# Turning the gathered embedding rows into three copies, with the first transfers on three engines, in a factorisation-machine tower

### Which function is being tuned?

```python
def _cin_layer(X0, Xi, W, b):
    H = W.shape[0]
    F0_, Fi = (X0.shape[1], Xi.shape[1])
    Wr = W.reshape(H, F0_, Fi)
    return jnp.einsum('hjk,bjd,bkd->bhd', Wr, X0, Xi) + b[None, :, None]
...
e = jnp.stack([tbl_0[ids[:, 0]], ..., tbl_38[ids[:, 38]]], axis=1)   # 1024 x 39 x 16
Xi = X0 = e
for W, b in [(W0, b0), (W1, b1), (W2, b2)]:                          # 128 outputs each
    Xi = _cin_layer(X0, Xi, W, b)
    res.append(Xi.sum(axis=2))
z = jnp.concatenate(res, axis=1)
h = jnp.concatenate([z, dense_ctx], axis=1)
h = jnp.maximum(h @ W_top1 + b_top1, 0.0)                            # 400 -> 512
h = jnp.maximum(h @ W_top2 + b_top2, 0.0)                            # 512 -> 256
y = h @ W_top3                                                       # 256 -> 1
```

### Which lines change?

The gathered rows `emb` are copied twice more along the free dimension (by ScalarE), so that one turn yields all three copies of the fields on 117 partitions; the second writing of `x0` goes away, and the three transfers for the left copies become one. For the first chunk the left factor is read from `x0` itself, the turned rows are written in two parts (the 32 rows of the first chunk, then the rest between the units), and the first shifted transfers are issued by SyncE, ScalarE and GpSimd. VectorE splits `w1` only once all gathers have landed. The weights of the first top layer move to buffers that come free at the end, and are loaded then. `left`, `shift`, `copy_emb` and `turned_rows` are new functions and stand in the diff in full.

```diff
--- before.py
+++ after.py
@@ -69,6 +69,12 @@
 GATHERS_FIRST = -(-(SLOTS - GATHER_FROM) // GATHER_STEP)
 GATHERS_START = 12
+PART = F // COPIES
+COPY_EMB_AT = TURN_AT[0] - 2
+FIRST_SHIFTS = {"SP": (0, 2, 4, 5, 6), "ACT": (1,), "POOL": (3,)}
+HEAD_ROWS = CHUNK // D
 TOP_STEPS = 2 * (TOP1 // P + TOP2 // P + 1)
@@ -101,19 +107,18 @@
         b2_sb = sb("b2_sb", [P, 1])
...
         b2_d = sb("b2_d", [P, 1])
-        wt1 = sb("wt1", [P, N_CIN, TOP1])
-        wt1_dense = sb("wt1_dense", [DENSE, TOP1])
         wt3 = sb("wt3", [P, TOP2 // P])
...
         ids_cur = sb("ids_cur", [P, F], I32)
-        emb = sb("emb", [P, F * D])
-        x0 = sb("x0", [2 * F, BLOCK_COLS])
+        emb = sb("emb", [P, COPIES * F * D])
+        x0 = sb("x0", [PAIRS, BLOCK_COLS])
         x0_copies = sb("x0_copies", [PAIRS, 2, CHUNK])
...
         x0_t = sb("x0_t", [P, TILES, JPAD])
-        z = sb("z", [PAIRS, Z_RING, CHUNK])
+        z_rows = sb("z", [P, Z_RING, CHUNK])
+        z = z_rows[0:PAIRS]
         z_hi = sb("z_hi", [PAIRS, Z_RING, CHUNK], F32R)
...
         x1_hi = sb("x1_hi", [P, BLOCK_COLS], F32R)
@@ -126,6 +131,9 @@
...
+        wt1 = z_rows[:, 0:N_CIN, :]
+        wt1_dense = x0_shifted[0:DENSE, B // CHUNK, :]
         dense = x0_shifted[0:DENSE, 0:B // CHUNK, :].rearrange("p a n -> p (a n)")
         wt2 = x0_diag[:, 0:TPC].rearrange("p a b j -> p (a b j)")[:, 0:TOP1 // P * TOP2].rearrange(
@@ -157,7 +165,8 @@
         top_in = sem("top_in")
...
         ids_in = sem("ids_in")
-        emb_in = sem("emb_in")
+        emb_in = [sem(f"emb_in{i}") for i in range(COPIES)]
+        emb_copied = sem("emb_copied")
         out_done = sem("out_done")
         w0_folded = sem("w0_folded")
@@ -168,10 +177,12 @@
...
         x0_set = sem("x0_set")
-        x0_twice = sem("x0_twice")
+        x0_head = sem("x0_head")
...
         shifted_in = [sem(f"shifted_in{i}") for i in range(A_RING)]
+        shifted_first = sem("shifted_first")
         x0_turned = sem("x0_turned")
...
         z_set = sem("z_set")
@@ -220,21 +231,29 @@
...
+        def left(k, c):
+            return x0[:, 0:CHUNK] if once(k) and k == 0 and c == 0 else x0_copies[:, c % 2, :]
         def pair_products(eng, k, c, t):
...
             place = (UNITS * c + t) % A_RING
-            fills = UNITS * CHUNKS // A_RING * k + (UNITS * c + t) // A_RING + 1
-            if t == 0:
-                eng.wait_ge(copies_in[c % 2], 16 * COPIES * (2 * k + c // 2 + 1))
+            fills = UNITS * CHUNKS // A_RING * k + (UNITS * c + t) // A_RING + 1 - (place in FIRST_SHIFTS["POOL"])
+            if t == 0 and not (once(n) and n == 0):
+                eng.wait_ge(copies_in[c % 2], 16 * (2 * k + c // 2 + 1))
             if not (once(n) and n == 0):
...
                 eng.wait_ge(z_lo_set, n - Z_RING + 1)
-            eng.wait_ge(shifted_in[place], 16 * COPIES * fills)
-            eng.tensor_tensor(z[:, b, :], x0_shifted[:, place, :], x0_copies[:, c % 2, :], ALU.mult).then_inc(z_set, 1)
+            if once(n) and n in FIRST_SHIFTS["POOL"]:
+                eng.wait_ge(shifted_first, 16 * COPIES)
+            else:
+                eng.wait_ge(shifted_in[place], 16 * COPIES * fills)
+            eng.tensor_tensor(z[:, b, :], x0_shifted[:, place, :], left(k, c), ALU.mult).then_inc(z_set, 1)
         def pair_low_parts(eng, k, c, t):
@@ -248,6 +267,18 @@
             eng.tensor_tensor(z_lo[:, b, :], z[:, b, :], z_hi[:, b, :].bitcast(F32),
...
+        def shift(eng, k, c, t):
+            n = UNITS * (CHUNKS * k + c) + t
+            place = (UNITS * c + t) % A_RING
+            if not (once(n) and n < A_RING):
+                eng.wait_ge(z_set, n - A_RING + 1)
+            signal = shifted_first if once(n) and n in FIRST_SHIFTS["POOL"] else shifted_in[place]
+            for g in range(COPIES):
+                by = min(COPIES * t + g, F // 2)
+                eng.dma_start(x0_shifted[F * g:F * (g + 1), place, :],
+                              x0[by:by + F, CHUNK * c:CHUNK * (c + 1)]).then_inc(signal, 16)
         def pairs(eng, k, c, u):
             t, r = divmod(u - Z_AT, STEP)
@@ -271,13 +302,13 @@
             sp.dma_start(w0_rev_raw, w0_rev).then_inc(w0_in, 16)
...
             sp.dma_start(w2_sb[:, :, :], w2).then_inc(w2_in, 16)
-            for t, d in ((wt1[:, :, :], w_top1), (wt1_dense[:, :], w_top1_dense), (bt1[:, :], b_top1),
-                         (bt2[:, :], b_top2), (wt3[:, :], w_top3)):
+            for t, d in ((bt1[:, :], b_top1), (bt2[:, :], b_top2), (wt3[:, :], w_top3)):
                 sp.dma_start(t, d).then_inc(top_in, 16)
             def next_ids(k):
-                sp.wait_ge(emb_in, 16 * F * k)
+                for part in range(COPIES):
+                    sp.wait_ge(emb_in[part], 16 * PART * k)
                 src = ids[k] if once(k) else ids[bass.ds(k, 1)].rearrange("a p f -> (a p) f")
...
@@ -293,41 +324,29 @@
                     sp.dma_start(x0_diag[rows, TPC * (c % 2):TPC * (c % 2 + 1), r, 0:F],
...
-            def shift(k, c, t):
-
-                n = UNITS * (CHUNKS * k + c) + t
-                place = (UNITS * c + t) % A_RING
-                if not (once(n) and n < A_RING):
-                    sp.wait_ge(z_set, n - A_RING + 1)
-                for g in range(COPIES):
-                    by = min(COPIES * t + g, F // 2)
-                    sp.dma_start(x0_shifted[F * g:F * (g + 1), place, :],
-                                 x0[by:by + F, CHUNK * c:CHUNK * (c + 1)]).then_inc(shifted_in[place], 16)
-
             def chunk_inputs(k, c):
...
                     sp.wait_ge(x0_set, ETR * (k + 1))
-                    sp.dma_start(x0[F:2 * F, :], x0[0:F, :]).then_inc(x0_twice, 16)
                 if not (once(chunk) and chunk < 2):
...
                     sp.wait_ge(z_set, UNITS * (chunk - 1))
-                for g in range(COPIES):
-                    sp.dma_start(x0_copies[F * g:F * (g + 1), c % 2, :],
-                                 x0[0:F, CHUNK * c:CHUNK * (c + 1)]).then_inc(copies_in[c % 2], 16)
-                if c == 0:
-                    sp.wait_ge(x0_twice, 16 * (k + 1))
-                    sp.nop(nofuse=True)
+                sp.dma_start(x0_copies[:, c % 2, :], x0[:, CHUNK * c:CHUNK * (c + 1)]).then_inc(copies_in[c % 2], 16)
                 for t in range(UNITS):
-                    shift(k, c, t)
-                    if t == 2 and not (once(chunk) and chunk == 0):
+                    shift(sp, k, c, t)
+                    if t == 2:
                         diagonal(k if c > 0 else k - 1, (c - 1) % CHUNKS)
             next_ids(1)
+            sp.wait_ge(x0_head, ETR)
+            for t in FIRST_SHIFTS["SP"]:
+                shift(sp, 0, 0, t)
+            sp.dma_start(x0_copies[:, 0, :], x0[:, 0:CHUNK]).then_inc(copies_in[0], 16)
+            sp.wait_ge(x0_set, ETR)
             sp.wait_ge(mask_in, 16 * DIAG_RING)
-            for c in range(CHUNKS):
+            for c in range(1, CHUNKS):
                 chunk_inputs(0, c)
...
             chunk_inputs(1, 0)
@@ -343,6 +362,9 @@
             diagonal(BLOCKS - 1, CHUNKS - 1)
...
             sp.dma_start(dense, dense_t).then_inc(top_in, 16)
+            sp.dma_start(wt1_dense, w_top1_dense).then_inc(top_in, 16)
+            sp.wait_ge(z_lo_set, UNITS * CHUNKS * BLOCKS)
+            sp.dma_start(wt1, w_top1).then_inc(top_in, 16)
             sp.wait_ge(y_done, TILES * BLOCKS - TPC)
...
@@ -355,7 +377,7 @@
             def gather(f):
                 gp.indirect_dma_start(emb[:, D * f:D * f + D], None, tables[f],
-                                      bass.IndirectOffsetOnAxis(ap=ids_cur[:, f:f + 1], axis=0)).then_inc(emb_in, 16)
+                                      bass.IndirectOffsetOnAxis(ap=ids_cur[:, f:f + 1], axis=0)).then_inc(emb_in[f // PART], 16)
             def block_of(k, gathered, prepares, gathers):
@@ -380,6 +402,9 @@
             for f in range(F):
...
+            gp.wait_ge(x0_head, ETR)
+            for t in FIRST_SHIFTS["POOL"]:
+                shift(gp, 0, 0, t)
             gp.wait_ge(emb_turned, ETR)
...
             for f in range(GATHERS_START):
@@ -396,13 +421,26 @@
...
-                    act.wait_ge(copies_in[1], 16 * COPIES * (CHUNKS // 2) * k)
+                    act.wait_ge(copies_in[1], 16 * (CHUNKS // 2) * k)
                     for place in range(A_RING):
-                        act.wait_ge(shifted_in[place], 16 * COPIES * (UNITS * CHUNKS // A_RING) * k)
+                        fills = UNITS * CHUNKS // A_RING * k - (place in FIRST_SHIFTS["POOL"])
+                        act.wait_ge(shifted_in[place], 16 * COPIES * fills)
                 act.wait_ge(emb_turned, ETR * k + r + 1)
-                act.activation(
-                    x0[0:F, :].rearrange("p (b d) -> p d b", d=D)[:, 4 * r:4 * r + 4, :],
-                    turn_bank(k, r)[0:F, :].rearrange("p (d b) -> p d b", d=4), ACT.Copy).then_inc(x0_set, 1)
+                turned_rows(k, r, 0, BLOCK_ROWS).then_inc(x0_set, 1)
+            def copy_emb(k, lo, hi):
```

(43 more changed lines are left out.)

### What does the profiler show before the change?

The page is one execution under the profiler, slowest core; times in us unless marked ns, Lnnn a source line. Parts: engine busy times, 40 slices in busy tenths (PEclk is TensorE's granted clock), DMA queues, the critical chain, the costliest instruction groups (busy, mean ns, idle before and its releaser), DMA issues. The chain is left out here.

```text
span 1369.8 us, 25759 instructions
## 1 busy us (share of the span) xinstructions
PE 1270.4 (93%) x5752; PEld 1005.4 (73%) x5752; DVE 1125.2 (82%) x2774; ACT 1065.2 (78%) x3043; POOL 860.3 (63%) x747
## 2 busy tenths in 40 slices
PE   0169999999999999999999999999999999999999
PEld 0047778887778877787778778787778778887753
DVE  2059989899997999799997989789997999899930
ACT  1138888789887898788887898788887899789831
POOL 7638858775787658774786758774787645454000
PEclk9999999999999999999999999999999999999999
DMA  7133213211321213211321113211321212211000
GB/s 245 22 89 79 60 48 78 63 48 35 83 68 45 52 46 82 57 47 30 88 63 47 49 48 78 59 48 31 85 64 46 54 47 76 58 48 31 16 1 0
DMA packets 75153, 79.21 MB, mean 58 GB/s; under 512 B 37715, under 2 KB 43987, under 8 KB 74462
## 3 DMA queue, kind: packets, MB, share of 16 engines
q1 hardware_dynamic: 65046, 75.48, 19.6%
q0 software_dynamic: 9984, 2.58, 2.2%
HBM read 11.52 MB, written 0.00 MB: 8 GB/s over the span
## 5 line engine op out<-in xcount | busy, mean ns | idle before, releaser
L466 ACT ACTIVATE terms<-ps_t,x_t 128x128 f32<-128x128 f32 x2560 | 870.6, 557 | 138.6 <-PE ps_t L699 74.9
L575 DVE SCALAR_TENSOR_TENSOR dve_sum<-ps_t,x_t,dve_sum 128x128 f32<-128x128 f32 x1920 | 548.5, 344 | 83.6 <-PE ps_t L699 79.1
L697 PE MATMUL ps_t<-w_hi,x_hi 128*128 128x512 f32 (+1 forms) x1280 | 529.1, 413 | 16.0 <-DVE terms L575 7.2
L698 PE MATMUL ps_t<-w_lo,x_hi 128*128 128x512 f32 (+1 forms) x1280 | 499.6, 390 | 0.0
L699 PE MATMUL ps_t<-w_hi,x_lo 128*128 128x512 f32 (+1 forms) x1280 | 499.1, 390 | 0.0
L248 POOL TENSOR_TENSOR z_lo<-z,z_hi 117x512 fp32r<-117x512 f32 x216 | 280.9, 1301 | 297.1 <-ACT z_hi L430 295.2
L550 DVE TENSOR_REDUCE x<-terms 128x64 f32<-128x1408 f32 x256 | 412.0, 1610 | 0.0
L357 POOL DMA_INDIRECT emb<-in_tbl,ids_cur x312 | 306.5, 983 | 76.1 <-issue 53.3
L697 PEld LDWEIGHTS ps_t<-w_hi,x_hi 128*128 128x128 f32 x1280 | 241.8, 189 | 85.5 <-DVE terms L575 22.2
L237 POOL TENSOR_TENSOR z<-x_shifted,x_copies 117x512 f32<-117x512 f32 x215 | 279.5, 1300 | 32.6 <-DMA x_shifted<-x 31.5
L699 PEld LDWEIGHTS ps_t<-w_hi,x_lo 128*128 128x128 f32 x1280 | 241.3, 189 | 52.0
(11 more groups left out here) (54 smaller groups left out, 517.6 us busy)
## 6 DMA issues: line engine op xcount, KB each, us to landing
x_shifted<-x SPq DMA_DIRECT2D x672, 78.0 KB
x_copies<-x SPq DMA_DIRECT2D x96, 78.0 KB
emb<-in_tbl,ids_cur POOLq DMA_INDIRECT x312
x_diag<-x_t SPq DMA_DIRECT2D x256, 9.8 KB
y_sb<-in_w SPq DMA_DIRECT2D x1, 2496.0 KB, 13.3
w_sb<-in_w SPq DMA_DIRECT2D x1, 2496.0 KB, 19.1
x<-x SPq DMA_DIRECT2D x8, 312.0 KB
x_diag<-in_mask SPq DMA_DIRECT2D x8, 160.0 KB, 2.8
```

The costliest lines, as they stand in the source:

```text
L466: ins = act.activation(terms[:, s % 2, :, JB * n + x], ps_t[(BANKS * s + q) % T_RING][:, H * x:H * (x + 1)], ACT.Copy, scale=x0_t[:, s, j: ...
L575: dve.scalar_tensor_tensor(to, t_j, x0_t[:, s, j:j + 1], b1_sb[:, :] if n == 0 else mine, ALU.mult, ALU.add).then_inc(dve_steps, 1)
L697: pe.matmul(ps, x1_hi[:, cols], w1_hi[:, js], start=True, stop=False)
L698: pe.matmul(ps, x1_hi[:, cols], w1_lo[:, js], start=False, stop=False)
```

### What were the times without the change?

| | us |
|---|---|
| time, median of 3 runs (1371.4 to 1372.45) | 1372.21 |
| time of the profiled execution | 1371.61 |
| its span | 1369.8 |
| TensorE matmuls busy | 1270.4 (93%) |
| VectorE busy | 1125.2 (82%) |
| ScalarE busy | 1065.2 (78%) |
| GpSimd busy | 860.3 (63%) |

### Did it help?

About level: a run takes 0.16% more time than it did.

| | before | after |
|---|---|---|
| time, median of 20 runs each | 1372.48 us | 1375.3 us |
| lowest to highest | 1371.4 to 1373.58 | 1370.8 to 1377.48 |
| ratio after/before, 95% interval | | 1.0016 [1.001, 1.0023] |
| span of the profiled execution | 1369.8 us | 1373.9 us |
| mean granted clock in it | 1.000 | 0.994 |

The kernel became slower by 0.16%. Its runs also spread over 6.7 us, where those of before spread over 2.2 us.

A forecast was written before the change was run, and what follows sets the result against it. TensorE was taken to bind from the first main matmul on (160.09 us busy of 163.00), so the gain was sought before it. 1372.2 - 11.7 (earlier start) + 2 (copies in the blocks) = 1362.5 us, range 1358 to 1367 us.

The forecast's parts named there:

- The gain at the start: Before the first main matmul: the main matmuls start about 11.7 us earlier, near 80.4 us instead of 92.09 us.
- The gathers: At the start: with the split of w1 behind them, the 5.82 us gather should last 0.94 us, 4.88 us less.
- The units: Six products after the first: every 2.1 us instead of 2.4 us with three issuing engines, another 2 us gained.
- The late top weights: End of the kernel: the top weights, loaded late, land before the last block ends; no cost charged.
- The first product: At the start: 4.06 us behind the shifts' start as before, so near 62.0 us instead of 71.73 us, 9.7 us earlier.
- The price of the copy: Every later block: ScalarE's copy of about 1.25 us makes TensorE's turn wait; 0.3 us for seven blocks each, 2 us.
- The turn: At the start: with 117 columns loaded it keeps its 3.6 us; no extra time charged in the blocks.
- The other side of the bet: Seven blocks: late bank returns by ScalarE cost TensorE 1.8 us each; about 1373, up to 1376 us; chance of slower 0.03.

### Why was the prediction wrong?

**The main cause.** The gain at the start came nearly as forecast, 9.5 us against 11.7 us, but the blocks lost 13.6 us behind it where 2 us were charged. In every block TensorE now stands about 1.5 us until ScalarE has copied the gathered rows, then runs a turn with 117 loaded columns instead of 39, and in five of seven blocks the clock falls to half for 3.41 us right behind. The wait was charged at 0.3 us per block and cost 0.8 us, the wide turn was charged at nothing in the blocks and cost 1.0 us, and the falls, which were no term, cost 1.5 us each. With the copy merely started three slots earlier, the wait and these falls were gone and the kernel took 1362.6 us, 0.64% less than before the change and some 12 us less than the changed kernel. That this is the forecast 1362.5 us is luck: the wide turn (6.3 us in six blocks, not charged) is still in it, and so is a gain in the blocks of some 7 us that the forecast did not have either.

**What held.** The gathers: with the split of w1 behind them the one of 5.82 us was gone, and the shifts started at 58.25 us (57.9 us forecast). The units then came every 2.0 us (65.18, 67.18, 69.17 us; 2.1 us forecast), since each waits for product, high part and low part. The late top weights and the single transfer of the left copies together cost nothing: with wait and wide turn left out the kernel took 1355.1 us.

**The first product, mis-sized by 3 us.** It was put 4.06 us behind the first issue, the distance of before, and came 6.93 us behind it (58.25 to 65.18 us). Three engines now issue at once, and each transfer takes longer to issue: 1.32 us each on ScalarE's queue (three in 3.96 us) and 0.98 us on SyncE's (15 in 14.69 us), where SyncE alone had issued 21 in 16.48 us, 0.78 us each. But the first unit's three issues end only 0.5 us later than in the old pace (2.8 us behind the first issue, not 2.3 us); the rest lies between the last of them and the product, 4.1 us instead of 1.7 us. Probably these data shared the way with transfers of units that are needed later; no run tried it. Faster units gave back a part.

**The price of the copy, mis-sized.** I charged 0.3 us per block, because TensorE waited there before anyway (0.9 us for ScalarE's copy of the turned rows). The copy takes 1.25 us and was put two slots before the turn, but ScalarE came to it only when TensorE had issued its last matmul before the turn: that one starts at 469.63 us, the copy at 470.11 us. The distance in the program was eaten by the lag between the engines. Alone, this wait cost 5.5 us over seven blocks, 0.8 us each: it stood in for the old wait of 0.9 us instead of adding to it.

**The turn, whose cost was read in the wrong place.** I took it from the start, where 16 transposes with 39 columns take 3.6 us, and the wide ones take 3.73 us there indeed: either way one starts 213 ns behind the other. But the start runs at half clock, although the profile of before gives 1.00 for it: a matmul of 512 columns takes 0.63 us there and 0.39 us from 97 us on. In the blocks each weight load of 117 columns takes 292 ns instead of 144 ns, so that the transposes start 200 ns apart instead of 107 ns, and four take 0.87 to 1.04 us instead of 0.60 to 0.63 us. Alone the wide turn cost 6.3 us in the six blocks in which it was tried, 1.0 us each. The Trainium skill, TensorE: Matmul & The Clock Gate, section LDWEIGHTS (loading the stationary operand), has the load grow with the columns, at columns/1.2 ns; as an estimate that is 98 ns for 117 columns. The trace agrees that it grows with them and has it three times as long.

**The clock, which was no term at all.** It was at 1.00 in all blocks of the kernel before, and I did not ask what would bring it down. Before each of the five falls TensorE stood 1.5 us and ran four transposes with wide loads. In the profiled executions with the wait alone (1360.5 us) or the wide turn alone (1361.4 us) no turn was followed by a fall; with both the cost exceeded the sum of the two by 7.4 us, and five falls of 1.5 us each are 7.6 us. The 20 runs of the changed kernel fit: the two whose mean clock is 0.998 took 1371.3 and 1371.7 us, the six whose mean clock is 0.993 or 0.994 took 1375.1 to 1375.7 us. In the other twelve the mean is about 0.01 lower, presumably because their record also holds a start at half clock (the one profiled execution with a mean of 0.990, without the copy, has 0.51 from 60 to 88 us and 1.00 from 88 us on). Among them too the time rises as the clock falls, from 1370.8 us at 0.989 to 1377.2 and 1377.5 us at 0.983. So the number of falls varies from run to run, and with it the time: that is the spread of 6.7 us. The Trainium skill, TensorE: Matmul & The Clock Gate, section Why this matters for your kernels, asks for no long idle gaps between bursts of matmuls. The traces agree with the direction, but the gaps here were 1.5 us, shorter than those it names, and a gap of that size with narrow loads behind it did nothing.

**The other side of the bet.** The way to a slower kernel was named with nearly the right time (1373 to 1376 us, 1.8 us lost per block), but through banks returned late; TensorE's waits for banks scaled by ScalarE are 0.2 us in all. The size of the loss was met by luck, its way was not. It deserved more than 3%.

**What stays open.** Why the clock stayed up in the first two blocks of the profiled execution with the same wait and turn, and which part of the stretch decides: with the copy started earlier TensorE stood 2.30 us twice, for another reason, and the clock fell at the end of the first standstill and not of the second. Nor is it known why the main matmuls follow each other 3 to 5 ns sooner after the change, in which most of that gain of some 7 us in the blocks lies; the changed blocks have fewer transfers to issue and their buffers lie elsewhere, and neither was tried.

### What carries over to other kernels?

An operation moved to an engine that keeps pace with TensorE should be issued a few slots ahead of its user, not just before: its price is the wait it makes, and three slots were worth some 12 us here. Take the cost of an instruction from the stage in which it will run most often, since a load that hides behind slow matmuls at the start sets the pace in the loop. And when a change adds a wait and slower instructions at the same place in a loop at full clock, look for stretches at half clock behind it before counting only the two.

### What did the runs show of the hardware?

- In five of seven blocks the clock fell behind a standstill of only 1.5 us when four loads of 117 columns followed (473.0 us and four more times), and in none behind the same standstill with loads of 39 columns. A standstill of 2.30 us in the main part was followed by a fall once and once not. Each fall lasted 3.41 us and, where it could be read, cost 1.5 us.
- The loads of 117 columns, read 64 bytes apart in each partition, took 292 ns, those of 39 columns read so 144 ns, those of 128 adjacent columns 189 ns in the main matmuls and 142 ns in the turn of the left copies.
- While three engines issued transfers at the same time, one took 1.32 us to issue on ScalarE's queue and 0.98 us on SyncE's; on SyncE's alone it had been 0.78 us. ScalarE's queue was not tried alone.
- A gather issued during VectorE's split of w1 took 5.82 us; with the same split behind the gathers none took more than 1.54 us.
